# A new order of steps on four engines of a three-layer graph attention kernel

**Profile.** One profiled execution on the slowest core, in us unless ns is written; L12 is line 12 of the kernel. 1 busy time (PEld: TensorE's weight loads), 2 busy tenths in 40 slices (PEclk: granted clock), 3 DMA queues, 4 the chain that ended last, 5 costly groups with the idle time before them and its releaser, 6 DMA issues.

```text
span 113.8 us, 2575 instructions; the slowest of 8 cores (109.8 to 113.8 us)
## 1 busy us (share of the span) xinstructions
PE 101.2 (89%) x724; PEld 89.8 (79%) x724; DVE 83.5 (73%) x355; ACT 81.4 (72%) x231; POOL 56.5 (50%) x91
## 2 busy tenths in 40 slices
PE   5982599999999999999999999999999997796750
...
PEclk9998555899999999999999999999999999999998
...
DMA packets 6864, 7.12 MB, mean 63 GB/s; under 512 B 577, under 2 KB 6337, under 8 KB 6850
## 3 DMA queue, kind: packets, MB, share of 16 engines
...
...
## 4 chain that ended last, share of the span: by engine, by line
PE 78%; issue 6%; ACT 5%; DVE 3%; DMA 3%; POOL 2%; ACTq 0%; DVEq 0%; POOLq 0%
PE bank L990 18%; PE bank L1079 13%; PE bank L966 12%; PE bank L1013 11%; PE bank L996 9%; PE bank L933 3%; PE bank L1060 3%; DMA x_in<-in_x 3%; PE bank L920 2%; PE bank L983 2%; PE bank L1131 2%; ACT p_d L528 2%; ACT r_d L622 2%; POOL xn_a L416 1%; PE bank L914 1%
## 5 line engine op out<-in xcount | busy, mean ns | idle before, releaser
L432 POOL TENSOR_SCALAR s_b<-s_b,inv_b 128x256 f32<-128x256 f32 x32 | 15.3, 496 | 12.1 <-DVE inv_b L799 12.1
L528 ACT ACTIVATE s_b<-s_b,min_b 128x256 f32<-128x256 f32 x32 | 16.0, 513 | 0.3 <-DVE min_b L716 0.3
L1079 PE MATMUL bank<-pT_b,xl 128*128 128x128 f32 x128 | 15.8, 275 | 0.0
L1079 PEld LDWEIGHTS bank<-pT_b,xl 128*128 128x128 f32 x128 | 15.0, 192 | 0.0
L420 POOL TENSOR_TENSOR h1T_lo<-h1T,h1T_hi 128x512 fp32r<-128x512 f32 x8 | 10.2, 1286 | 6.2 <-DVE h1T L810 6.1
L716 DVE CUSTOM_DVE_ANT_0 s_b<-bank,maskT 128x256 f32<-128x256 f32 x32 | 11.8, 420 | 0.7 <-ACT bank L540 0.6
L540 ACT ACTIVATE bank<-bank 128x512 f32<-128x512 f32 x20 | 10.7, 590 | 1.5 <-PE bank L1060 1.2
L404 POOL TENSOR_TENSOR rstd_a<-veps_a,minus_half 128x2 f32<-128x2 f32 x4 | 2.8, 699 | 15.5 <-DVE veps_a L740 15.5
L456 POOL TENSOR_TENSOR u_d<-u_d,y 128x256 f32<-128x256 f32 x6 | 4.6, 775 | 11.6 <-DVE u_d L889 11.6
L990 PE MATMUL bank<-w_hi,hT_hi_a 128*128 128x264 f32 (+1 forms) x32 | 10.2, 336 | 0.0
L503 ACT ACTIVATE pT_b<-bank 128x512 f32<-128x512 f32 x16 | 9.1, 598 | 0.7 <-PE bank L966 0.7
...
## 6 DMA issues: line engine op xcount, KB each, us to landing
...
```

What stands on the lines that cost most here:

```text
L432: last = nc.gpsimd.tensor_scalar(s[:, n, h, :], s[:, n, h, :], inv_b[b % 2][:, n, h:h + 1], 1.0, ALU.mult, ALU.mult)
L528: last = nc.scalar.activation(dst[:, i, :], src[:, i, :], ACT.Exp, bias=bias[:, i:i + 1], scale=-1.0, accum_out=sums[:, i:i + 1])
L1079: last = nc.tensor.matmul(to, xl[b % 2][:, k, h * F:(h + 1) * F], pT_b[b % 2][:, n, h, k, :], start=(k == 0), stop=(k == KC - 1))
```

**Old kernel.**

| | before |
|---|---|
| median of 3 runs | 114.6 us (114.45 to 115.12) |
| profiled execution, slowest core (4) | span 113.8 us |
| spans of the other cores | 109.8 to 112.6 us |
| TensorE busy | 101.2 us (89%) |
| VectorE / ScalarE / GpSimd busy | 83.5 / 81.4 / 56.5 us |
| TensorE share of the chain that ended last | 78% |

**Computes.**

```python
h = relu(layernorm(x))
# block one: GAT layer with 4 heads of 128, ELU, GAT layer with 1 head of 256
xl = h @ W1                                  # (256, 512)
e = leaky_relu(asrc[:, None] + adst[None, :], 0.2)
attn = softmax(where(adj | eye, e, -1e9), axis=source)
h = elu(attn.T @ xl + b1)                    # second layer: the same with W2, 1 head
x = x + (attn2.T @ (h @ W2) + b2)
# block two
h = relu(layernorm(x)); Wh = h @ W
att = softmax(where(adj > 0, leaky_relu(e_src + e_dst), -9e15), axis=2)
att = where(att < 16th largest of its row, 0, att)
x = x + elu(att @ Wh)
```

**Patch.** The lists of TensorE, VectorE, ScalarE and GpSimd are written in another order, and TensorE's steps get other PSUM banks. Each list has the same steps as before, and the functions are untouched. Some of what moves: warmB goes from behind xlLB of graph 1 to behind the first two transposes; xlHA of graph 0 goes ahead of wa1; xlHB of graph 1 goes ahead of termsT_a.0; on VectorE setup_dve goes behind aggr_a.0; on ScalarE hT_hi_d of graph 3 goes ahead of l_d0.2.

```diff
--- before.py
+++ after.py
 ORDER = {
     "pe": """
-        warmA@0 xnT_a0.0@0 xnT_a1.0@1 b1@2 wa1@3 xnT_a0.1@4 xnT_a1.1@5 xlHB0.0@6 xlLB0.0 xlHB1.0@7 xlLB1.0
-        xlHA0.0@0 termsT_a.0@1 xlHA1.0@3 xlLA0.0 xlLA1.0 t_b.0@2,6,1,7 xlHB0.1@4 xlHB1.1@0 xlLB0.1 warmB@3 wa2@3
-        xlHA0.1@5 xlLA0.1 xnT_a0.2@2 xnT_a1.2@6 xnT_a0.3@1 xlLB1.1 wa3@7 xlHA1.1@5 xlLA1.1 xlHA0.2@3
-        termsT_a.1@2 pT_bB0.0@4 pT_bA0.0@0 xlLA0.2 pT_bA1.0@6 xlHB0.2@2 xlLB0.2 t_b.1@5,7,0,4 pT_bB1.0@6
-        o_bA0.0@1 o_bB0.0 o_bA1.0@6 o_bB1.0 xlHB1.2@5 xlLB1.2 xnT_a1.3@7 w2_sums@0 pT_bA0.1@4 xl_cH0.0@1
-        xl_cH1.0@0 xl_cL0.0 xl_cL1.0 xlHB0.3@6 xlLB0.3 termsT_c.0@7 pT_bB0.1@2 xlHB1.3@4 termsT_a.2@5 pT_bA1.1@1
-        t_c.0@3 o_bA0.1@0 o_bB0.1 pT_bB1.1@7 t_b.2@2,5,1,3 xlLB1.3 xlHA1.2@7 xlLA1.2 o_bA1.1@0 o_bB1.1 xlHA0.3@2
...
-        pT_c0.3@6 pT_c1.3@2 o_d1.0@0 xnT_d0.1@1 xnT_d1.1@7 o_c0.3@3 o_c1.3@4 whH0.1@5 whL0.1 r_d.1@6 xnT_d0.2@2
-        whH1.1@0 xnT_d1.2@1 whL1.1 whH0.2@7 whL0.2 whH1.2@3 whL1.2 r_d.2@4 xnT_d0.3@2 xnT_d1.3@1 whH0.3@6
-        whH1.3@5 whL0.3 whL1.3 r_d.3@0 pT_d0.1@4 pT_d1.1@2 o_d0.1@1 o_d1.1@7 pT_d0.2@3 pT_d1.2@4 o_d0.2@2
-        o_d1.2@0 pT_d0.3@1 pT_d1.3@3 o_d0.3@6 o_d1.3@4
+        warmA@0 xnT_a0.0@0 b1@1 xnT_a1.0@2 warmB@3 xlHA0.0@3 xlHA1.0@4 xlLA0.0 wa1@5 xlLA1.0 xnT_a0.1@6
+        xnT_a1.1@7 xlHB0.0@1 xlLB0.0 xlHB1.0@0 xlLB1.0 xlHB0.1@2 xlHB1.1@3 termsT_a.0@5 xnT_a0.2@6 xlLB0.1
+        xlHA0.1@1 xlLA0.1 t_b.0@4,7,0,5 xlLB1.1 xlHA1.1@1 wa2@2 xlHA0.2@6 xlLA1.1 wa3@4 w2_sums@7
+        termsT_a.1@2 pT_bA0.0@0 xlHB0.2@5 xlLB0.2 pT_bB0.0@3 t_b.1@7,4,2,1 xlLA0.2 pT_bA1.0@0 o_bA0.0@3
+        o_bB0.0 pT_bB1.0@0 xnT_a1.2@4 o_bA1.0@7 o_bB1.0 xnT_a0.3@0 xlHB1.2@3 xlLB1.2 xl_cH0.0@4 xl_cL0.0
+        xlHA1.2@5 pT_bA0.1@1 xl_cH1.0@2 xl_cL1.0 termsT_a.2@7 xnT_a1.3@0 xlLA1.2 termsT_c.0@1 pT_bB0.1@6
+        pT_bB1.1@4 xlHB0.3@2 pT_bA1.1@7 t_c.0@3 xlLB0.3 o_bA0.1@5 o_bB0.1 t_b.2@1,6,0,7 pT_c0.0@3 o_bA1.1@4
...
+        whH0.1@6 o_c0.3@7 o_c1.3@1 whL0.1 r_d.1@3 xnT_d0.2@0 xnT_d1.2@5 whH1.1@2 whL1.1 whH0.2@4 whL0.2
+        whH1.2@7 whL1.2 xnT_d0.3@1 xnT_d1.3@0 r_d.2@5 whH0.3@3 whL0.3 whH1.3@1 r_d.3@0 whL1.3 pT_d0.1@6
+        pT_d1.1@5 o_d0.1@6 o_d1.1@2 pT_d0.2@0 pT_d1.2@5 o_d0.2@6 o_d1.2@4 pT_d0.3@7 pT_d1.3@3 o_d0.3@0
+        o_d1.3@1
     """,
     "dve": """
-        setup_dve bn_a.0 aggr_a.0 veps_a.0 w1_lo bn_a.1 aggr_a.1 veps_a.1 hT_lo_a0.0 hT_lo_a1.0 wa1_lo bn_a.2
-        bn_a.3 aggr_a.2 parts_a0.0 xl_outB0.0 parts_a1.0 aggr_a.3 negT.0 veps_a.2 xl_outB1.0 hT_lo_a0.1
-        xl_outA0.0 negT.1 veps_a.3 xl_outA1.0 e_bA0.0 hT_lo_a1.1 e_bB0.0 e_bA1.0 parts_a0.1 e_bB1.0 inv_bA0.0
-        inv_bA1.0 xl_outA0.1 wa2_lo inv_bB0.0 hT_lo_a0.2 parts_a1.1 xl_outB0.1 xl_outB1.1 hT_lo_a1.2 inv_bB1.0
...
-        elu_d1.0 hT_lo_d0.1 hT_lo_d1.1 y_c0.3 bn_d0.3 y_c1.3 target_d0.1 bn_d1.3 aggr_d.3 veps_d.3 hT_lo_d0.2
-        target_d1.1 hT_lo_d1.2 e_d0.1 e_d1.1 target_d0.2 target_d1.2 top8_d0.1 top8_d1.1 rest_d0.1 rest_d1.1
-        top16_d0.1 e_d0.2 e_d1.2 hT_lo_d0.3 hT_lo_d1.3 top16_d1.1 kept_d0.1 kept_d1.1 target_d0.3 target_d1.3
-        top8_d0.2 top8_d1.2 rest_d0.2 rest_d1.2 e_d0.3 e_d1.3 top16_d0.2 top16_d1.2 kept_d0.2 kept_d1.2
-        top8_d0.3 elu_d0.1 rest_d0.3 top8_d1.3 top16_d0.3 rest_d1.3 elu_d1.1 kept_d0.3 top16_d1.3 kept_d1.3
-        elu_d0.2 elu_d1.2 elu_d0.3 add_d0.3 elu_d1.3 add_d1.3
+        bn_a.0 aggr_a.0 setup_dve veps_a.0 w1_lo bn_a.1 aggr_a.1 hT_lo_a0.0 hT_lo_a1.0 veps_a.1 xl_outA0.0
+        wa1_lo bn_a.2 aggr_a.2 veps_a.2 parts_a0.0 hT_lo_a0.1 parts_a1.0 xl_outB0.0 xl_outA1.0 hT_lo_a1.1
+        xl_outB1.0 bn_a.3 parts_a0.1 xl_outA0.1 xl_outB0.1 negT.0 hT_lo_a0.2 e_bA0.0 e_bB0.0 e_bA1.0
+        aggr_a.3 wa2_lo inv_bA0.0 parts_a1.1 inv_bB0.0 e_bB1.0 xl_outB1.1 veps_a.3 wa3_lo inv_bA1.0
...
+        bn_d0.2 y_c1.2 elu_d0.0 bn_d1.2 aggr_d.2 veps_d.2 hT_lo_d0.1 elu_d1.0 inv_c0.3 hT_lo_d1.1 y_c0.3
+        inv_c1.3 bn_d0.3 y_c1.3 target_d0.1 bn_d1.3 aggr_d.3 veps_d.3 e_d0.1 hT_lo_d0.2 target_d1.1
+        hT_lo_d1.2 top8_d0.1 e_d1.1 rest_d0.1 target_d0.2 target_d1.2 top16_d0.1 top8_d1.1 hT_lo_d0.3
+        hT_lo_d1.3 kept_d0.1 e_d0.2 target_d0.3 rest_d1.1 e_d1.2 top16_d1.1 target_d1.3 top8_d0.2 kept_d1.1
+        top8_d1.2 rest_d0.2 e_d0.3 e_d1.3 rest_d1.2 top16_d0.2 top16_d1.2 kept_d0.2 kept_d1.2 top8_d0.3
+        elu_d0.1 rest_d0.3 top8_d1.3 top16_d0.3 rest_d1.3 kept_d0.3 top16_d1.3 elu_d1.1 kept_d1.3 elu_d0.2
+        elu_d1.2 elu_d0.3 add_d0.3 elu_d1.3 add_d1.3
     """,
     "act": """
-        w1_hi hT_hi_a0.0 hT_hi_a1.0 wa1_hi b1_out terms_a.0 hT_hi_a0.1 hT_hi_a1.1 l_b0.0 l_b1.0 w2_hi p_bA0.0
-        p_bA1.0 p_bB0.0 wa2_hi hT_hi_a0.2 hT_hi_a1.2 wa3_hi p_bB1.0 terms_a.1 pT_outB0.0 pT_outA0.0 pT_outA1.0
...
-        pT_c_out1.3 u_d1.0 relu_d1.0 hT_hi_d0.1 hT_hi_d1.1 l_d0.1 hT_hi_d0.2 hT_hi_d1.2 l_d1.1 p_d0.1 p_d1.1
-        wh_out0.1 wh_out1.1 l_d0.2 l_d1.2 hT_hi_d0.3 hT_hi_d1.3 p_d0.2 p_d1.2 wh_out0.2 wh_out1.2 pT_d_out0.1
-        pT_d_out1.1 l_d0.3 l_d1.3 u_d0.1 relu_d0.1 u_d1.1 p_d0.3 p_d1.3 pT_d_out0.2 wh_out0.3 pT_d_out1.2
-        relu_d1.1 wh_out1.3 u_d0.2 relu_d0.2 u_d1.2 relu_d1.2 pT_d_out0.3 pT_d_out1.3 u_d0.3 relu_d0.3 u_d1.3
-        relu_d1.3
+        w1_hi hT_hi_a0.0 b1_out hT_hi_a1.0 wa1_hi hT_hi_a0.1 hT_hi_a1.1 terms_a.0 hT_hi_a0.2 w2_hi l_b0.0
+        l_b1.0 p_bA0.0 wa2_hi p_bB0.0 p_bA1.0 wa3_hi w2s_out terms_a.1 pT_outA0.0 p_bB1.0 pT_outB0.0 l_b0.1
...
+        p_c0.3 u_d0.0 relu_d0.0 p_c1.3 hT_hi_d0.1 u_d1.0 pT_c_out0.3 relu_d1.0 pT_c_out1.3 hT_hi_d1.1 l_d0.1
+        hT_hi_d0.2 hT_hi_d1.2 p_d0.1 l_d1.1 p_d1.1 hT_hi_d0.3 hT_hi_d1.3 l_d0.2 wh_out0.1 l_d1.2 p_d0.2
+        l_d0.3 p_d1.2 pT_d_out0.1 wh_out1.1 l_d1.3 pT_d_out1.1 p_d0.3 u_d0.1 relu_d0.1 wh_out0.2 u_d1.1
+        p_d1.3 wh_out1.2 wh_out0.3 pT_d_out0.2 wh_out1.3 relu_d1.1 pT_d_out1.2 u_d0.2 relu_d0.2 pT_d_out0.3
+        u_d1.2 pT_d_out1.3 relu_d1.2 u_d0.3 relu_d0.3 u_d1.3 relu_d1.3
     """,
     "pool": """
-        rstd_a.0 xn_a0.0 xn_a1.0 rstd_a.1 xn_a0.1 xn_a1.1 rstd_a.2 xn_a0.2 rstd_a.3 xn_a1.2 xn_a0.3 xn_a1.3
-        w2_lo norm_bA0.0 norm_bA1.0 norm_bB0.0 norm_bB1.0 norm_bA0.1 h1_lo0.0 h1_lo1.0 norm_bB0.1 norm_bA1.1
...
+        rstd_a.0 xn_a0.0 xn_a1.0 rstd_a.1 xn_a0.1 xn_a1.1 rstd_a.2 xn_a0.2 xn_a1.2 w2_lo norm_bA0.0
+        norm_bB0.0 norm_bA1.0 rstd_a.3 norm_bB1.0 xn_a0.3 xn_a1.3 h1_lo0.0 norm_bA0.1 h1_lo1.0 norm_bB0.1
...
     """,
```

More of the change, by code:

```diff
@@ L41 @@
-        xl_cH1.0@0 xl_cL0.0 xl_cL1.0 xlHB0.3@6 xlLB0.3 termsT_c.0@7 pT_bB0.1@2 xlHB1.3@4 termsT_a.2@5 pT_bA1.1@1
-        t_c.0@3 o_bA0.1@0 o_bB0.1 pT_bB1.1@7 t_b.2@2,5,1,3 xlLB1.3 xlHA1.2@7 xlLA1.2 o_bA1.1@0 o_bB1.1 xlHA0.3@2
-        xlLA0.3 xl_cH0.1@5 pT_c0.0@1 pT_c1.0@3 termsT_a.3@7 xlHA1.3@2 xlLA1.3 o_c0.0@1 t_b.3@0,3,2,7 o_c1.0@6
-        xl_cL0.1 pT_bA0.2@1 pT_bA1.2@4 xl_cH1.1@6 xl_cL1.1 pT_bB0.2@1 pT_bB1.2@4 o_bA0.2@0 xnT_d0.0@3 o_bA1.2@1
-        xnT_d1.0@4 o_bB0.2 whH0.0@3 whL0.0 termsT_c.1@2 o_bB1.2 whH1.0@7 whL1.0 r_d.0@4 t_c.1@3 pT_bB0.3@2
@@ L46 @@
-        pT_bA0.3@5 pT_bA1.3@6 xl_cH0.2@0 xl_cL0.2 o_bA0.3@1 o_bB0.3 xl_cH1.2@2 xl_cL1.2 pT_bB1.3@3 pT_c0.1@5
-        o_bA1.3@4 o_bB1.3 termsT_c.2@7 xl_cH0.3@6 xl_cL0.3 t_c.2@3 o_c0.1@0 xl_cH1.3@1 xl_cL1.3 pT_c1.1@2
-        pT_c0.2@7 pT_c1.2@5 pT_d0.0@4 termsT_c.3@3 o_c1.1@2 pT_d1.0@0 t_c.3@7 o_d0.0@5 o_c0.2@3 o_c1.2@4
-        pT_c0.3@6 pT_c1.3@2 o_d1.0@0 xnT_d0.1@1 xnT_d1.1@7 o_c0.3@3 o_c1.3@4 whH0.1@5 whL0.1 r_d.1@6 xnT_d0.2@2
-        whH1.1@0 xnT_d1.2@1 whL1.1 whH0.2@7 whL0.2 whH1.2@3 whL1.2 r_d.2@4 xnT_d0.3@2 xnT_d1.3@1 whH0.3@6
@@ new lines @@
+        o_bB0.0 pT_bB1.0@0 xnT_a1.2@4 o_bA1.0@7 o_bB1.0 xnT_a0.3@0 xlHB1.2@3 xlLB1.2 xl_cH0.0@4 xl_cL0.0
+        xlHA1.2@5 pT_bA0.1@1 xl_cH1.0@2 xl_cL1.0 termsT_a.2@7 xnT_a1.3@0 xlLA1.2 termsT_c.0@1 pT_bB0.1@6
+        pT_bB1.1@4 xlHB0.3@2 pT_bA1.1@7 t_c.0@3 xlLB0.3 o_bA0.1@5 o_bB0.1 t_b.2@1,6,0,7 pT_c0.0@3 o_bA1.1@4
+        o_bB1.1 xlHA0.3@3 xl_cH0.1@5 pT_c1.0@1 xl_cL0.1 xlHB1.3@6 xlLB1.3 xlLA0.3 o_c0.0@0 pT_bA0.2@7
+        termsT_a.3@2 pT_bB0.2@1 o_c1.0@5 t_b.3@4,7,0,2 pT_bA1.2@5 o_bA0.2@1 o_bB0.2 pT_bB1.2@3 xl_cH1.1@5
@@ new lines @@
+        xl_cL1.1 xnT_d0.0@4 o_bA1.2@7 o_bB1.2 xlHA1.3@3 xlLA1.3 termsT_c.1@0 xnT_d1.0@2 whH0.0@4 pT_bA0.3@5
+        t_c.1@3 whL0.0 pT_bA1.3@0 xl_cH0.2@1 whH1.0@5 r_d.0@2 o_bA0.3@7 whL1.0 pT_bB0.3@3 xl_cL0.2
+        xl_cH1.2@6 xl_cL1.2 pT_bB1.3@2 o_bB0.3 o_bA1.3@3 o_bB1.3 termsT_c.2@0 pT_c0.1@1 xl_cH0.3@2 pT_c1.1@7
+        t_c.2@0 o_c0.1@1 xl_cL0.3 xl_cH1.3@3 xl_cL1.3 pT_c0.2@4 o_c1.1@7 termsT_c.3@1 pT_c1.2@0 pT_d0.0@5
+        o_c0.2@4 t_c.3@6 pT_d1.0@2 o_d0.0@7 o_c1.2@1 xnT_d0.1@0 o_d1.0@5 pT_c0.3@3 pT_c1.3@2 xnT_d1.1@4
@@ L57 @@
-        xl_outA0.0 negT.1 veps_a.3 xl_outA1.0 e_bA0.0 hT_lo_a1.1 e_bB0.0 e_bA1.0 parts_a0.1 e_bB1.0 inv_bA0.0
-        inv_bA1.0 xl_outA0.1 wa2_lo inv_bB0.0 hT_lo_a0.2 parts_a1.1 xl_outB0.1 xl_outB1.1 hT_lo_a1.2 inv_bB1.0
-        wa3_lo xl_outA1.1 hT_lo_a0.3 negT.2 e_bA0.1 parts_a0.2 e_bB0.1 e_bA1.1 e_bB1.1 inv_bA0.1 h1_b0.0 h1_b1.0
```

(27 more changed lines are left out.)

16 lines of the change are left out of this document (12 added, 4 removed).

**Forecast.** The prediction took TensorE to bound the kernel from about 16 to 92 us. It summed 114.6 - 3 - 0.5 + 1 - 0.4 = 111.7 us, then 112.0 us with new waits in the middle; range 109.2 to 114.3 us.

**Effect.** The edit cost 3.3% of the run time.

The kernel after takes 118.12 us (median of 6 runs, 117.56 to 119.96) where the kernel before takes 114.53 us in the same comparison. The ratio is 1.033, with a 95% interval from 1.023 to 1.043: slower by about 3.6 us. The forecast was 112.0 us, with a range from 109.2 to 114.3. In three of the six runs, the profiled one of 119.4 us among them, one die took longer than the other or the time lay well above the fastest, and the ratio leaves these out; their mean granted clock over the cores is that of the other three (0.942).

The account below looks back on a forecast made before the run.

Parts of the forecast that it names:

- the forecast's terms for the front: Start of the kernel: 3 us off the path behind wa1, 0.5 us of wa1's own time back, 1 us lost to setup_dve.
- The gap ahead of wa1: Start, TensorE idle for wa1's late weights: twelve xlHA and xlLA products plus warmB fill it, about 3 us saved.
- warmB counted as 1.25 us of pure saving: Start: warmB, 1.25 us where it stood, moves into the gap ahead of wa1, as part of the 3 us.
- setup_dve's delay: Start, VectorE: first transposes put off by 1.6 us, so fillers at half clock end about 1 us after the weights arrive.
- The end: hT_hi_d of graph 3 comes earlier, closing most of 1.40 us idle ahead of its projection; VectorE busy, so 0.4 us gained.
- The middle: Middle of the kernel: some gain lost to new waits, taking the sum of 111.7 us to 112.0 us.
- The rival named in the forecast: Middle: TensorE waits, for ScalarE above all, 5% idle or 3.8 us, time 115.8 us; slower by over 1% had chance 0.10.

**Why the prediction was wrong.**

The main cause: two steps of the front were moved, and both cost time on TensorE, much of it by its clock. VectorE's setup (setup_dve) went in between the first statistics of x and what hangs on them, and the warm-up zeros (warmB, five products that nobody reads) left their place ahead of wa2. With both put back, and all the rest of the new order kept, the kernel took 115.25 us, 1.002 times the time before (0.998 to 1.007), against 118.12 us and 1.033 for the kernel after. With setup_dve alone put back it was 116.46 us (1.015), with warmB alone 117.17 us (1.028). The mean span of the eight cores over all timed runs tells the two apart better: over the kernel before it is 3.2 to 3.7 us longer after, 0.7 with setup_dve put back, 2.6 with warmB put back and 0.1 with both. So setup_dve's move cost 2.5 to 3 us and warmB's 0.6 to 1.1 us.

Below, "idle" is time without TensorE work and "loss" is what half clock cost: TensorE's busy time times (1 - granted clock). Both are means of the eight cores of one profiled execution. From the kernel before to the kernel after, idle time in the first 15 us and loss before 24 us together fell by 1.2 us (7.6 to 6.4; the forecast's terms for the front make 2.5), the loss after 24 us rose by 3.5 us (the forecast had no term for it), idle time in the middle rose by 1.5 us (the forecast: 0.3), and that at the end fell by 0.3 us (0.4). The forecast was for the slowest core, and there even the front gained nothing: idle and loss together were 9.1 us on core 4 before and 9.8 us on core 1 after.

**The gap ahead of wa1 filled by xlHA and warmB, counted as 3 us: wrong, and the step that failed.** wa1 multiplies turned weights that came late, and TensorE stood idle for them. The forecast took 3 us off the path, as work moved into this gap. The gap was indeed filled, but not with time to spare. The fillers wait for the transposes, the transposes started at 7.8 to 8.9 us, and the fillers ran at half clock on most cores (the five zeros took 2.34 us on the slowest core, 1.25 before). wa1 started at 11.9 to 15.6 us, where it had started at 10.0 to 12.7 us. So the gap, 0.6 to 3.5 us wide depending on the core, turned into a queue ahead of weights that were there already: wa1 waited for nothing on any core. On the slowest core the fillers took 4.3 us, from 10.57 to 14.84 us. The forecast counted twelve products of xlHA and its low part; two of them stand behind wa1. It priced them at the pace of wa1's products of two columns, though they have 256; the other ten took 1.4 us at full clock (core 0) and 2.5 us at half clock (core 1), so this price came out near by luck. The idea itself holds in part: with setup_dve and warmB put back and xlHA still in the gap, idle and loss at the front were 5.5 us, 2.1 less than before. New idle time in the middle (1.1 us) and smaller entries took that back.

**warmB counted as 1.25 us of pure saving: wrong.** The forecast looked only at where the zeros would go, not at what they had done where they were. They stood ahead of wa2, and wa2 and wa3 are 24 products of two columns. Before, the clock stays at 1.00 (2.4 GHz) through them. After, it falls to 0.50 (1.2 GHz) on all eight cores between 23 and 30 us, and stays there for 6 to 7 us on seven of them and 10 us on one. That is the loss of 3.5 us. With warmB put back alone, seven of eight cores kept full clock there (0.2 us of loss). The time fell by only 0.6%, because the early zeros had shortened the first stretch at half clock (loss before 24 us 2.9 us, and 4.6 without them). With five zeros in both places the ratio was 1.021 (1.015 to 1.028), against 1.033 (1.023 to 1.043): more work and, by the mean core too, less time. In the old order, warmB moved early gave 1.024 (1.014 to 1.034) from four runs that spread by 3.6 us; the clock fell a second time on four of eight cores.

The Trainium skill, "TensorE: Matmul & The Clock Gate", under "What's actually happening" of Part 1, says that the throttled state is the default and that activity releases it. The trace agrees that the clock comes back while TensorE works, but activity alone didn't bring it back soon: on the slowest core after, it was at full only near 22.6 us, after more than 12 us of unbroken work. The section "HAM oscillation" of the same page tells of waits for DMA that throttle the engine again. Core 0 resembles that: it waited 1.75 us for the weights of wa3, and its clock fell within this wait. But such a wait isn't needed. Cores 1 and 4 waited for nothing: core 1 was busy for all of 25 to 30 us and at 0.50 through the 5 us behind it, with only wa2, wa3 and six products between them just ahead of the fall.

**setup_dve's delay, counted as 1 us: too small.** The forecast had the mechanism, 1.6 us of delay for the first transposes, and hid part of it behind the late weights. On the chain of the slowest core setup_dve takes 1.3 us, 0.99 us of it in two fills, and the first transposes start 1.4 us later on the mean core. The delay is passed on to what follows, and it keeps TensorE idle just ahead of the first fall of its clock. In the new order with setup_dve put back alone, idle time in the first 15 us fell from 3.5 to 2.4 us, the loss before 24 us from 2.9 to 1.5 and the loss after 24 us from 3.5 to 2.6. Moved alone in the old order, where the wait for weights shelters it in part, it cost 1.1% (1.2 us). In the new order with warmB put back, it is the difference between 1.028 and 1.002, 2.5% or about 3 us. There the fillers had used up the shelter: with setup_dve late wa1 waited for nothing, and with it back wa1 waits for its weights again on three of eight cores (0.55 to 1.13 us).

**The end, counted as 0.4 us: close.** TensorE's 1.40 us wait for hT_hi_d of graph 3 is gone, its waits for p_d grew from 1.1 to 2.1 us as VectorE is busy throughout, and the idle time from 88 us on is 7.3 us (before: 7.6).

**The middle, counted as 0.3 us: too small.** TensorE idled 0.1 us between 15 and 88 us before and 1.5 us after; 1.2 us are still there with the two front steps put back. 0.68 us is one wait: the bank that the transposes of layer c want is still held by scores of layer b, which VectorE reads late because mask_d.0 (1.44 us) stands ahead of them. With mask_d.0 moved later as well, the time was 114.72 us beside 114.78 before. The other waits there are short, and none was tested. The rival named in the forecast, TensorE waiting in the middle and a time of 115.8 us, was nearest to the measured time, but for another reason: what was slow was the clock at 23 to 37 us, and no wait of the slowest core in the middle was for ScalarE.

Two kernels that joined the front of one order to the rest of the other took 122.05 and 117.45 us. The cut itself added waits of up to 2.9 us, so they don't apportion the loss; but the second fall of the clock came with the front of the new order on all eight cores, and with the front of the old one on none. By the ratios the two moves are worth more together (0.031) than one by one (0.018 and 0.006), but each ratio is uncertain by 0.005 to 0.010, and by the mean core they simply add up. Open is why, with warmB early, the clock fell a second time on all cores in the new order and on half of them in the old one. wa2 and wa3 stand closer in the new order (six wide products between them, 14 before), and this was not tested alone.
